# Three stages of a mixture-of-experts block in one program block, with the later stages in parts of the first one's memory

**Profiler page.** How to read it: one execution, slowest core, us unless ns; L and a number is a source line. 1 busy time by engine, 2 the same in 40 slices (tenths; PEclk the granted TensorE clock), 3 DMA queues, 4 the chain that set the end, 5 groups by cost and what they waited for, 6 DMA issues and landing times. The chain is left out here.

```text
span 777.5 us, 16676 instructions
## 1 busy us (share of the span) xinstructions
PE 488.1 (63%) x3100; PEld 397.3 (51%) x3101; DVE 592.5 (76%) x3055; ACT 439.0 (56%) x1464; POOL 510.6 (66%) x644
## 2 busy tenths in 40 slices
PE   5866757648556574575635473877787777766171
PEld 4545546435445453454524242767676677755151
DVE  3999989999999999999994152676666576665087
ACT  2468887787778877877665310545554445444010
POOL 3335344786887868878687772577777777777263
PEclk9976786876678877788765577999999989998597
DMA  9940091010110101101011622444444444442195
GB/s 288 196 74 1 2 376 71 21 46 16 44 36 20 41 17 36 43 15 40 25 47 42 265 78 72 112 137 139 123 140 127 123 133 133 132 125 81 51 298 160
DMA packets 57947, 76.25 MB, mean 98 GB/s; under 512 B 10706, under 2 KB 48147, under 8 KB 57011
## 3 DMA queue, kind: packets, MB, share of 16 engines
q1 hardware_dynamic: 42162, 49.31, 22.7%
q0 software_dynamic: 12096, 24.37, 9.2%
q10 hardware_dynamic: 3648, 2.14, 1.0%
HBM read 43.76 MB, written 32.01 MB: 97 GB/s over the span
## 5 line engine op out<-in xcount | busy, mean ns | idle before, releaser
L1662 POOL DMA_INDIRECT results<-y,dest x186 | 179.6, 965 | 73.4 <-issue 46.3
L1353 POOL DMA_INDIRECT dispatch<-rec,rows_i x126 | 123.3, 978 | 37.5 <-issue 35.9
L542 PE MATMUL b_pt<-mats,e_all 128*82 128x128 f32 x168 | 57.2, 356 | 132.6 <-POOL e_all L993 132.6
L1689 PE MATMUL b_gu<-xT,w_now 128*128 128x128 f32 x744 | 107.8, 292 | 14.9 <-DVE w_now L1777 12.0
L1739 ACT ACTIVATE y<-b_y,rec 128x128 f32<-128x128 f32 x186 | 58.4, 368 | 97.9 <-PE b_y L1699 66.1
L1689 PEld LDWEIGHTS b_gu<-xT,w_now 128*128 128x128 f32 x744 | 98.7, 206 | 17.6 <-issue 12.1
L542 PEld LDWEIGHTS b_pt<-mats,e_all 128*82 128x82 f32 x168 | 25.4, 151 | 156.0 <-issue 152.3
L1103 DVE MATCH_REPLACE8 work<-top,work 128x164 f32<-128x164 f32 x336 | 101.5, 310 | 0.0
L993 POOL TENSOR_TENSOR e_all<-e_all,work 128x492 f32<-128x492 f32 x56 | 68.9, 1231 | 46.2 <-ACT e_all L823 45.5
L1793 DVE SCALAR_TENSOR_TENSOR chosen<-rec,before 128x64 f32<-128x64 f32 x186 | 40.7, 229 | 67.5 <-issue 45.3
L1094 DVE MAX8 top<-work 128x8 f32<-128x164 f32 x336 | 87.2, 313 | 0.0
(11 more groups left out here) (279 smaller groups left out, 1257.8 us busy)
## 6 DMA issues: line engine op xcount, KB each, us to landing
rec<-dispatch SPq DMA_DIRECT2D x186, 96.5 KB
w_gu<-in_w_gu SPq DMA_DIRECT2D x6, 1408.0 KB, 14.2
dispatch<-zeros SPq DMA_DIRECT2D x1, 6176.0 KB, 35.0
got<-results SPq DMA_DIRECT2D x8, 768.0 KB
w_d<-in_w_d SPq DMA_DIRECT2D x5, 704.0 KB, 7.6
results<-y,dest POOLq DMA_INDIRECT x186
dispatch<-rec,rows_i POOLq DMA_INDIRECT x126, 2.4
got<-results SPq DMA_DIRECT2D x8, 216.0 KB
```

The source lines that it names most:

```text
L542: pe.transpose(b_pt[0:HK, 0, t, :], pr[:, 0:HK], ident[:, :])
L1353: po.indirect_dma_start(self.dispatch, bass.IndirectOffsetOnAxis(rows[0:m, t, k:k + 1], 0), rec[0:m, t, :], None).then_inc(sent, 16)
L1662: po.indirect_dma_start(results, bass.IndirectOffsetOnAxis(dest[:, j, t:t + 1], 0), y[:, j, t, :], None).then_inc(stored[j], 16)
L1689: last = pe.matmul(b_gu[j % 3][:, half, t, :], w_now[:, j % 3, t, half * D:(half + 1) * D], xT[:, j, t, :], start=True, stop=True)
```

**Timings so far.**

| what | value |
|---|---|
| median of 3 runs | 778.69 us (776.08 to 781.28) |
| the profiled execution's own time | 779.31 us |
| its span in the trace | 777.5 us |
| mean granted clock of TensorE, as a share of full speed | 0.807 |
| DVE busy | 592.5 us (76%) |
| POOL busy | 510.6 us (66%) |
| PE busy | 488.1 us (63%) |
| ACT busy | 439.0 us (56%) |
| result scatters, L1662 POOL | 186, 965 ns each, 179.6 us busy |
| dispatch scatters, L1353 POOL | 126, 978 ns each, 123.3 us busy |

**Task.**

```python
h = tok(x)                                # 16 x 36 tokens, layer norm
h = concatenate([h, txt], axis=1)         # 16 x 164 x 128
h = h + attention(layernorm(h))           # 8 heads, softmax over the 25 largest scores
x = layernorm(h)
probs = softmax(x @ Wr); top_w, top_i = top_k(probs, 6); top_w = top_w / sum(top_w)
shared = sum(swiglu(x, sWg[e], sWu[e], sWd[e]) for e in range(2))
routed = sum(swiglu(x, Wg[e], Wu[e], Wd[e]) * gate[:, e:e + 1] for e in range(64))
out = shared + routed + x + h
```

**Patch.** The three blocks become one. `experts` and `combine` return functions for each engine, and the block of `attention` calls these at the end of each engine's program. Since memory can no longer be given back between blocks, one area of 10,860 columns (`arena`) holds the attention's large tiles, and the tiles of the later stages are laid over it; the eight PSUM banks are shared in the same way. GpSimd's two waits for landed scatters move to SyncE's queue. VectorE signals that the table is made (`aside_ready`), and TensorE, ScalarE and the loading queue wait for that once.

```diff
-        with ExitStack() as values:
-            v_all = sb("v_all", [HK, 2, 2, H, GW], where=values)
-            attention(nc, es, sb, bank, a, dict(locals()))
-        experts(nc, es, sb, bank, a, dict(locals()))
-        combine(nc, es, sb, bank, a, out, dict(locals()))
+        attention(nc, es, sb, bank, a, out, dict(locals()))
...
+        arena = lsb("arena", [P, ARENA])
...
-        scores = lsb("scores", [P, 4, GT, L])
-        work = lsb("work", [P, 4, GT, L])
-        e_all = lsb("e_all", [P, 4, GT, L])
+        scores = part(arena, 0, 4, GT, L)
+        work = part(arena, 1968, 4, GT, L)
+        e_all = part(arena, 3936, 4, GT, L)
...
+        banks = [b_q, b_k, b_x, b_scores[0], b_scores[1], b_scores[2], b_pt2[:, 0:512], b_pt2[:, 512:1024]]
...
+        late = experts(nc, lsb, sem, arena, banks, v), combine(nc, lsb, sem, arena, banks, out, v)
         with nc.Block() as block:
             @block.sync
             def _(sp):
...
                     sp.dma_start(v["w_d"][:, lo:hi, :], a["w_d"][:, lo:hi, :]).then_inc(v["wd_in"], 16)
+                for stage in late:
+                    stage[0](sp)
...
                 router.scatter(po, PAIRS - 1, 0, 3 * KE)
-                po.wait_ge(sent_b, 16 * 3 * KE)
-                po.wait_ge(router.sent, 16 * 3 * KE * (PAIRS - 1))
+                for stage in late:
+                    stage[1](po)
...
+                ve.sem_inc(aside_ready, 1)
                 shared.add(ve, 0)
...
                 router.add_base(ve, PAIRS - 1)
+                for stage in late:
+                    stage[4](ve)
...
 # experts
+    y = part(arena, 0, SB, TS, D)
+    xT = part(arena, 1536, SB, TS, P)
+    chosen = part(arena, 3072, SB, TS, NE)
+    rec = part(arena, 3936, SB, TS, REC)
+    w_now = part(arena, 6252, 3, TS, 2 * D)
+    hid = part(arena, 7788, SB, TS, P)
+    act_g = part(arena, 9324, SB, TS, P)
...
+    def sync(sp):
+        sp.wait_ge(v["aside_ready"], 1)
+        sp.wait_ge(v["router"].sent, 16 * 3 * KE * (PAIRS - 1))
+        sp.wait_ge(v["sent_b"], 16 * 3 * KE)
+        def load(i, first, last):
+            rows_ = tile_values(mybir.EngineType.SP, 0, TS * SB * i, TS * (LAST if last else SB), NE * CAP - P)
...
-                loop(po, body)
-                for j in range(SB):
-                    po.wait_ge(stored[j], 16 * TS * (BODIES if j < LAST else BODIES - 1))
+        loop(po, body)
+    def tensor(pe):
+        pe.wait_ge(v["wd_in"], 16 * 6)
+        pe.wait_ge(v["aside_ready"], 1)
+        pe.wait_ge(v["shared"].added, 2 * EARLY)
...
 # combine
+    total = part(arena, 0, RING, 3, D)
+    got = arena[:, 3840:3840 + RING * 3 * KE * D].rearrange("p (u t k d) -> p u t k d", u=RING, t=3, k=KE)
...
+    def sync(sp):
+        for j in range(SB):
+            sp.wait_ge(v["stored"][j], 16 * TS * v["times"][j])
+        for n in range(PAIRS):
```

More of the change, by code:

```diff
@@ L360, in attention @@
         part_no = lsb("part_no", [P, 1])
[L361 removed]
+        flat_w = arena[:, 1968:3936]
         past = flat_w[:, 0:2 * NE].rearrange("p (j e) -> p j e", j=2)
@@ L368, in attention @@
         b_tab = b_v
-        shared = Shared(nc, sb, bank, local, v, "", 0, dict(
+        shared = Shared(v, "", 0, sem, dict(
             act_g=flat_s[:, 0:NS * PT].rearrange("p (e c) -> p e c", e=NS),
@@ L726, in _ @@
                     shared.products(pe, k)
+                for stage in late:
+                    stage[2](pe)
             @block.scalar
@@ L948, in _ @@
                     shared.silu(act, k)
+                for stage in late:
+                    stage[3](act)
             @block.gpsimd
@@ L1514, with __init__ @@
 class Shared:
-    def __init__(self, nc, sb, bank, where, v, suffix, first, given=None):
+    def __init__(self, v, suffix, first, sem, given):
         self.w_gu, self.w_d, self.base, self.xT_all = v["w_gu"], v["w_d"], v["base"], v["xT_all"]
         self.first = first
[L1523 to L1530, removed]
+        self.act_g, self.hT, self.b_g, self.b_u, self.b_y = (given[n] for n in ("act_g", "hT", "b_g", "b_u", "b_y"))
         names = ("gu_done", "silu_ready", "h_ready", "y_done", "added")
         self.gu_done, self.silu_ready, self.h_ready, self.y_done, self.added = (
-            where.enter_context(nc.semaphore(n + "5" + suffix)) for n in names)
+            sem(n + "5" + suffix) for n in names)
     def products(self, pe, n):
@@ new lines, in experts @@
+    b_y = [t[:, 0:TS * D].rearrange("p (t r) -> p t r", t=TS) for t in banks[5:8]]
+    nth = lsb("nth", [P, SB, TS])
+    dest = lsb("dest", [P, SB, TS], I32)
+    marker = sem("marker4")
+    rec_in = [sem(f"rec_in{j}") for j in range(SB)]
+    xT_done = sem("xT_done4")
+    xT_ready = sem("xT_ready4")
+    w_ready = sem("w_ready4")
+    gu_done = sem("gu_done")
+    silu_ready = sem("silu_ready")
+    hid_ready = sem("hid_ready")
+    dest_ready = sem("dest_ready")
+    dve = sem("dve4")
+    y_done = sem("y_done4")
@@ new lines, in experts, with loop, tile_values @@
+    y_ready = sem("y_ready4")
+    stored = [sem(f"stored{j}") for j in range(SB)]
+    def loop(eng, body):
+        body(0, True, False)
+        with eng.Fori(1, BODIES - 1) as i:
+            body(i, False, False)
+        body(BODIES - 1, False, True)
+    def tile_values(engine, n, tile, count, hi):
+        at = table[0:1, n, tile:tile + count] if isinstance(tile, int) else table[0:1, n, bass.ds(tile, count)]
+        return nc.values_load_multi_w_load_instructions(
+            at, engines=[engine], min_val=0, max_val=hi,
+            skip_runtime_bounds_check_because="the table's entries are clamped when it is made")[1]
@@ new lines, in sync @@
+    def sync(sp):
[4 more added lines that the diff above has]
+            rows_ = tile_values(mybir.EngineType.SP, 0, TS * SB * i, TS * (LAST if last else SB), NE * CAP - P)
+            for j in range(LAST if last else SB):
+                if not first:
+                    sp.wait_ge(dest_ready, SB * (i - 1) + j + 1)
+                    sp.sem_inc(marker, 1)
+                    sp.wait_ge(y_ready, 2 * (SB * (i - 1) + j + 1))
+                    sp.sem_inc(marker, 1)
+                for t in range(TS):
+                    sp.dma_start(rec[:, j, t, :], dispatch[bass.ds(rows_[TS * j + t], P), :]).then_inc(rec_in[j], 16)
+        loop(sp, load)
@@ new lines, in gpsimd, with body, transposes, gate_up @@
+    def gpsimd(po):
+        def body(i, first, last):
+            for j in range(LAST if last else SB):
+                s = SB * i + j
+                po.wait_ge(y_ready, 2 * (s + 1))
+                po.sem_inc(marker, 1)
+                for t in range(TS):
+                    po.indirect_dma_start(results, bass.IndirectOffsetOnAxis(dest[:, j, t:t + 1], 0),
+                                          y[:, j, t, :], None).then_inc(stored[j], 16)
+        loop(po, body)
[3 more added lines that the diff above has]
+        pe.wait_ge(v["shared"].added, 2 * EARLY)
+        def transposes(j, i, s):
+            pe.wait_ge(rec_in[j], 16 * TS * (i + 1))
+            pe.sem_inc(marker, 1)
+            if not (isinstance(s, int) and s < 2):
+                pe.wait_ge(xT_ready, s - 1)
+                pe.sem_inc(marker, 1)
+            for t in range(TS):
+                last = pe.transpose(b_xT[j % 2][:, t, :], rec[:, j, t, 0:D], ident[:, :])
+            last.then_inc(xT_done, 1)
+        def gate_up(j, s):
+            pe.wait_ge(w_ready, TS * (s + 1))
+            pe.sem_inc(marker, 1)
+            pe.wait_ge(xT_ready, s + 1)
+            for t in range(TS):
+                for half in range(2):
+                    last = pe.matmul(b_gu[j % 3][:, half, t, :], w_now[:, j % 3, t, half * D:(half + 1) * D],
+                                     xT[:, j, t, :], start=True, stop=True)
+            last.then_inc(gu_done, 1)
+        def down(j, s, e):
+            pe.wait_ge(hid_ready, s + 1)
+            if not (isinstance(s, int) and s < 3):
+                pe.sem_inc(marker, 1)
+                pe.wait_ge(y_ready, 2 * (s - 2))
+            for t in range(TS):
+                last = pe.matmul(b_y[j % 3][:, t, :], hid[:, j, t, :],
+                                 w_d[:, bass.ds(e[t], 1), :].rearrange("p a n -> p (a n)"), start=True, stop=True)
+            last.then_inc(y_done, 1)
+        def body(i, first, last):
+            n = LAST if last else SB
+            e = tile_values(mybir.EngineType.PE, 1, TS * SB * i, TS * n, NE - 1)
+            for j in range(n):
+                s = SB * i + j
+                if not last or j + 1 < n:
+                    gate_up((j + 1) % SB, s + 1)
+                if not last or j + 3 < n:
+                    transposes((j + 3) % SB, i + (j + 3) // SB, s + 3)
+                down(j, s, e[TS * j:TS * (j + 1)])
+        transposes(0, 0, 0)
+        transposes(1, 0, 1)
+        gate_up(0, 0)
+        transposes(2, 0, 2)
+        loop(pe, body)
@@ new lines, in scalar, with take_xT, silu, scale_y @@
+    def scalar(act):
```

(169 more changed lines are left out.)

357 lines of the change are left out of this document (41 added, 316 removed).

**Estimate beforehand.** The prediction took the stops at both seams as the time to gain, with GpSimd's result scatters holding the expert stage between: 778.7 - 2.2 - 5.8 = 770.7 us, range 766.5 to 775.5 us.

**After the run.** Change in run time: -0.85%.

The changed kernel takes 772.69 us, median of 9 runs (767.88 to 774.15). The kernel before, on the same chips, takes 778.10 us, median of 9 runs (775.34 to 782.90). The ratio is 0.9915, 95% interval 0.9890 to 0.9939: 6.6 us faster, less than 1%. The profiled execution of the changed kernel has a span of 772.3 us.

What follows compares the result with a forecast made beforehand.

Steps and rivals of the forecast that it cites:

- Faster by over 1%: Outcome for the whole kernel given a chance of 0.54, against 0.43 for within 1% and 0.03 for slower by over 1%.
- First seam: From last dispatch scatter to first record load: load at about 477.7 us in place of 479.93 us, 2.2 us gained.
- the first term: At the seam after the dispatch scatters: 1.5 us from the end of their traffic until the loading queue goes on.
- twelve registers: Reading twelve row numbers into the loading queue's registers before the first record load: kept by the change, estimated at 1.2 us.
- Second seam: From last result scatter to first load of results: load at about 729.6 us in place of 735.38 us, 5.8 us gained.
- GpSimd's scatters set the pace between the seams: Expert stage: 186 result scatters, 1.27 us apart, hold it, so whatever moves the first one moves the second seam.
- The early products "give nothing": Shared expert's products now run under the result scatters' tail; no gain, as VectorE paces the last stage and keeps its work.
- The strongest counter-case: Tiles at other addresses: each of 186 result scatters takes 0.07 us more, adding 13 us, giving 784 us; slower chance 0.03.

**Why the prediction was right, and which of its terms were not.**

Predicted were 770.7 us and a range of 766.5 to 775.5 us; measured were 772.69 us. Faster by over 1% was given the larger chance, and it is 0.85% (0.61 to 1.10%).

**The main cause.** At two places of the kernel before, all engines stopped and a new block began, behind scatters that had to land. Without these stops the first load follows the last scatter after 3.51 us in place of 6.98 us, and after 2.35 us in place of 9.53 us. With both stops put back and all else as changed, the kernel took 1.0019 times the time before (0.9993 to 1.0045). With the first alone it took 0.9963, with the second alone 0.9965, and with neither 0.9915. The wait for the scatters itself costs about 2.3 us and stays.

What a stop takes is nearly all GpSimd's: a `DRAIN` instruction at the end of its block, after which all engines go on. The rows give the line of the block, the duration in ns (least, median, most) and the start. The first three are the three block ends of the kernel before, the last two the one block end of the changed kernel, GpSimd and ScalarE:

```profile
L437 POOLq DRAIN  x1: 3017/3017/3017, 475.5 to 475.5; - x1
L1638 POOLq DRAIN  x1: 6752/6752/6752, 728.4 to 728.4; - x1
L1877 POOLq DRAIN  x1: 569/569/569, 771.5 to 771.5; - x1
L448 POOLq DRAIN  x1: 7284/7284/7284, 764.8 to 764.8; - x1
L448 ACTq DRAIN  x1: 8/8/8, 770.6 to 770.6; - x1
```

At the first seam it takes 3.02 us of the 3.5 us, at the second 6.75 us of the 7.2 us, and it begins when the scatters have landed. With the stops put back it is there again, with 3.02 and 6.75 to 6.77 us. With GpSimd waiting for its scatters inside one block, and no such instruction there, the seams stayed short.

**First seam, forecast 2.2 us, measured 3.5 us.** The prediction put 1.5 us from the end of the traffic until the queue goes on, and 1.2 us for twelve registers. Neither figure was worked out from a row. The step that was off is the first term. The scatter at the second seam lands 2.23 us after its start, and the first load starts 0.12 us later. At the first seam the queue begins its register read at 473.9 us, 2.4 us after the last scatter's start; the read takes 0.95 us and the load starts 3.51 us after that scatter. So the registers cost at most 1.2 us, as estimated, and the time from the landing to the queue was mis-sized.

**Second seam, forecast 5.8 us, measured 7.2 us.** The same term was mis-sized in the same way: 1.5 us was put where 0.12 us was measured. With the stop put back here alone, the seam took 9.75 us again.

**GpSimd's scatters set the pace between the seams.** This was right in form: 186 of them in 235.3 to 238.3 us, and what moved the first of them moved the last. But the 3 us between those figures is a gap that four of nine traces have, the changed kernel's among them: its first scatter starts 5.0 us earlier than before, its last only 2.1 us. At that gap TensorE's granted clock had been 0.50 for a few us, just before ScalarE stood still for 3.7 us with its register reads.

**The early products "give nothing".** This was the step that failed. They cost 2.9 us in the changed kernel's trace, and 2.3 us in the one with GpSimd's waits kept. The prediction looked at VectorE's work alone, which is the same. But a stage that does its first TensorE work early leaves TensorE idle afterwards: 16.1 us here, after which the granted clock was 0.50 (1.2 GHz) and the next group of twelve products took 2.90 us in place of 1.57 us, on VectorE's path. With TensorE given 28 products that nobody needs, in that gap, the clock stayed at 1.00, the group took 1.57 us, and the eight reductions took 29.49 us in place of 32.48 us (29.55 us in the kernel before). That is the trace of one execution; the whole time of that kernel was only 0.7 us less by the ratio, within the noise.

The Trainium skill, "TensorE: Matmul & The Clock Gate", Part 1, says that the array runs at 1.2 GHz after idling and at 2.4 GHz once busy, and that the number of slow products differs from run to run. The traces agree with the first, by the clocks just named. On the second they show less. With the late products held until the scatters had landed, the group that began 5.8 us after TensorE's first product took 2.93 us. In the three kernels with a stop at the second seam it took 1.59 to 1.60 us at the same distance. These are different kernels, and no two traces of one kernel were compared.

**The end, not foreseen: 1.5 us.** From the last large reduction's start to the end it takes 6.4 us in the three kernels whose last block holds only the last stage, and 7.9 us in the six whose last block holds the expert stage too. This is the same `DRAIN` of GpSimd, in the rows above. Before, it took 0.57 us and was over long before ScalarE, which waits for the stored output, was done at 777.2 us. Now it starts at 764.8 us and takes 7.28 us, to 772.1 us, while ScalarE is done at 770.6 us: 1.5 us stick out. In the six kernels it takes 7.27 to 7.29 us, in the three 0.56 to 0.57 us. So the change did not get rid of the long wait, but moved it to the end, where most of it is hidden.

**Sum.** Seams 10.65 us, less 2.9 us, less 1.5 us, is 6.2 us, beside 6.6 us by the ratio. Two terms that were too small (8.0 us in place of 10.65 us) and two losses that were left out (4.4 us) partly cancelled. That the forecast came within 2 us of the measured time is in part luck.

**The strongest counter-case**, scatters slower by 0.07 us each because their tiles lie elsewhere, did not come: one takes 965 ns in both kernels.

**What to carry to other kernels.**

A stop of all engines behind a DMA costs more than the DMA's landing: here 3.5 and 7.2 us on top of it, nearly all of it the `DRAIN` of the GpSimd engine that had issued the scatters. Look for that row at each end of a block, the last one too. Let the one queue that needs the data wait for it, and let every other engine run on into the next stage; who holds the wait is all the same.

When that lets TensorE run ahead, look at what it does next. Here it idled for 16.1 us before work on the path, and the products behind the idle time ran at half the clock. Work that is of no use early can be better left where it raises the clock just before it is needed, as it did in the three kernels with a stop at the second seam. A wait that holds it back may not be enough: here it brought 1.1 of the 2.9 us.

When a change is worth more in its own rows than in the total, cut both traces at the same events. The table then shows which stretch gave the rest back. An experiment for such a stretch, or the rows of the engines' own queues, can then show why; here the queue rows explained the end.

**What the runs showed of the hardware that was not expected.**

- The stop and the new block cost 3.5 us at the first seam (7.05 against 3.51 us) and 7.4 us at the second (9.75 against 2.35 us). GpSimd's `DRAIN` is 3.02 us of the one and 6.75 to 6.77 us of the other.
- The length of this `DRAIN` goes with the scatters that GpSimd issued in the block: 0.56 to 0.57 us with none, 3.02 us with the 126 dispatch scatters, 6.75 to 7.27 us with the 186 result scatters, 7.28 to 7.29 us with both. It does not wait for them to land: at the end of the changed kernel it starts 39 us after the last scatter has landed. What it does in that time is open, and no run changed the number of scatters alone.
- The Trainium skill, "Runtime: NRT & Kernel Launch", section "Instruction fetch mechanics", says that a branch to code outside the fetched pages has to wait for a fetch. No such wait shows here: at the second seam the engines meet at 735.3 us and the first load starts at 735.38 us. The DMA view of the kernel before has no packets of an instruction queue from 471 to 481 us or from 722 to 736 us.
- A granted clock of 0.50 came back to 1.00 at different distances from TensorE's first product: after 5.8 us the same group of products was fast in three traces and slow in another.
